# Moving the second net's down product to other PSUM banks, and rearranging the low halves around the rank passes

**Profiler page.** One profiled execution on the slowest core, in us unless ns is written; L12 is line 12 of the kernel. 1 busy time (PEld: TensorE's weight loads), 2 busy tenths in 40 slices (PEclk: granted clock), 3 DMA queues, 4 the chain that ended last, 5 costly groups with the idle time before them and its releaser, 6 DMA issues.

```text
span 402.5 us, 5705 instructions; the slowest of 8 cores (398.5 to 402.5 us)
## 1 busy us (share of the span) xinstructions
PE 383.8 (95%) x2321; PEld 339.8 (84%) x2321; DVE 278.5 (69%) x399; ACT 247.0 (61%) x249; POOL 226.9 (56%) x101
## 2 busy tenths in 40 slices
PE   6799999999999999999999999969996999999995
PEld 5588888988888999999999999958874876888884
DVE  4886221469898979799989977995999345356204
ACT  3576443598688688898978879876732334433300
POOL 1686447567866765775576585574744242455313
PEclk9899999999999999999999999969998999999999
DMA  7967555565555564655555555625552654655402
GB/s 215 304 182 223 178 178 175 195 206 182 190 178 186 184 205 159 188 179 170 195 165 201 161 194 173 181 81 192 182 201 63 195 160 158 209 186 181 158 0 104
DMA packets 20186, 70.62 MB, mean 175 GB/s; under 512 B 2240, under 2 KB 2496, under 8 KB 20160
## 3 DMA queue, kind: packets, MB, share of 16 engines
q1 hardware_dynamic: 20160, 70.26, 54.5%
HBM read 69.21 MB, written 1.05 MB: 175 GB/s over the span
## 4 chain that ended last, share of the span: by engine, by line
PE 76%; DVE 11%; DMA 6%; ACT 5%; issue 1%; SPq 1%; DVEq 0%
PE ps L406 9%; PE ps L408 9%; PE ps L407 9%; PE ps L423 8%; PE ps L422 8%; PE ps L424 8%; PE ps L477 7%; PE ps L478 7%; PE ps L479 7%; DVE ranks L861 3%; ACT signs L602 3%; DMA w_raw<-w_ag 2%; PE ps L348 2%; ACT w_hi L548 2%; DVE below L823 1%; DMA w_raw<-w_b 1%
## 5 line engine op out<-in xcount | busy, mean ns | idle before, releaser
L679 POOL TENSOR_TENSOR w_lo<-w_raw,w_hi 128x1024 fp32r<-128x1024 f32 (+1 forms) x90 | 221.9, 2475 | 160.0 <-ACT w_hi L548 160.0
L548 ACT ACTIVATE w_hi<-w_raw 128x1024 fp32r<-128x1024 f32 (+1 forms) x131 | 136.0, 1050 | 99.7 <-DMA w_raw<-wd_a 38.0
L422 PE MATMUL ps<-xnT,w_hi 128*128 128x256 f32 x344 | 97.2, 282 | 0.0
L424 PE MATMUL ps<-xnT,w_lo 128*128 128x256 f32 x344 | 96.6, 281 | 0.0
L423 PE MATMUL ps<-xnT,w_hi 128*128 128x256 f32 x344 | 96.6, 281 | 0.0
L823 DVE TENSOR_SCALAR_CACHE_REDUCE below<-keys,cand 128x2752 uint8<-128x2752 f32 x31 | 95.2, 3070 | 0.0
L602 ACT ACTIVATE signs<-keys,cand 128x2752 bf16<-128x2752 f32 x31 | 80.0, 2580 | 0.1
L743 DVE TENSOR_TENSOR w_lo<-w_raw,w_hi 128x1024 fp32r<-128x1024 f32 (+1 forms) x41 | 68.2, 1680 | 17.0 <-ACT w_hi L548 16.8
L406 PE MATMUL ps<-w_hi,xnT 128*128 128x512 f32 (+1 forms) x176 | 65.5, 372 | 0.0
L422 PEld LDWEIGHTS ps<-xnT,w_hi 128*128 128x128 f32 x344 | 65.3, 190 | 0.0
L408 PE MATMUL ps<-w_hi,xnT 128*128 128x512 f32 (+1 forms) x176 | 65.2, 371 | 0.0
(11 more groups left out here) (108 smaller groups left out, 386.2 us busy)
## 6 DMA issues: line engine op xcount, KB each, us to landing
w_raw<-w_b SPq DMA_DIRECT2D x43, 512.0 KB, 4.7
w_raw<-wd_b SPq DMA_DIRECT2D x22, 512.0 KB, 3.5
w_raw<-wd_a SPq DMA_DIRECT2D x22, 512.0 KB, 3.9
w_raw<-w_ag SPq DMA_DIRECT2D x20, 512.0 KB, 5.8
w_raw<-w_au SPq DMA_DIRECT2D x20, 512.0 KB, 4.7
x_res<-x SPq DMA_DIRECT2D x4, 256.0 KB, 5.6
w_raw<-w_ag_rest SPq DMA_DIRECT2D x2, 384.0 KB, 3.7
w_raw<-w_au_rest SPq DMA_DIRECT2D x2, 384.0 KB, 3.8
```

The source lines that it names most:

```text
L422: pe.matmul(dst, hi, xnT[:, 0, k, :], start=(k == 0), stop=False)
L424: ins = pe.matmul(dst, lo, xnT[:, 0, k, :], start=False, stop=(k == KC - 1))
L548: act.activation(w_hi[q][:, 0:w], w_raw[q][:, 0:w], ACT.Copy).then_inc(hi_act, 1)
L679: pool.tensor_tensor(w_lo[q][:, 0:w], w_raw[q][:, 0:w], w_hi[q][:, 0:w].bitcast(F32), ALU.subtract).then_inc(lo_pool, 1)
```

**Timings so far.**

| what | value |
|---|---|
| profiled execution | 404.32 us; span of its slowest core 402.5 us (398.5 to 402.5) |
| TensorE busy | 383.8 us (95%) |
| VectorE, ScalarE, GpSimd busy | 278.5, 247.0, 226.9 us |
| granted TensorE clock, 260 to 280 us | 0.83 |
| granted TensorE clock, 280 to 300 us | 1.00 |
| granted TensorE clock, 300 to 310 us | 0.83 |
| starts of two down products, apart | 0.43 us at 265.45 to 270.7 us, 0.23 us after 271.8 us |

**Task.**

```python
xn = layernorm(x)                                   # x: 2048 tokens x 1024
# first net ("a"): the half of the gate values smallest in magnitude becomes zero
s = silu(xn @ Wg_a.T)                               # 2048 x 2752
s[rows, top_k(-abs(s), 1376)] = 0
a = (s * (xn @ Wu_a.T)) @ Wd_a.T
# second net ("b"): a plain gated net
b = (silu(xn @ Wg_b.T) * (xn @ Wu_b.T)) @ Wd_b.T
out = x + a * silu(b)
```

**Patch.** The down product of the second net moves from banks 0, 1, 4, 5 to banks 4 to 7, so TensorE waits at its start for parts 0 to 8 of the hidden values and for all six turn groups to be split, and not for part 9. The last turn moves from tile slot 86 to 82, the others by up to four slots. VectorE takes the low halves of tiles 94 and 97 in place of 97 and 99; the second rank pass moves from step 94 to 95 and its keep pass from 96 to 97. Both silus of the second net's result are put ahead of the high half that ScalarE makes in that step. `B_PIECES` and `OUT_PIECES` give (token tile, columns, bank).

```diff
--- before.py
+++ after.py
@@ -56,7 +56,7 @@
 
 TURNS = SLABS
 TURN_BANK = 6
-COVER_BANKS = (2, 6, 7)
+COVER_BANKS = (0, 1, 2)
 ZERO_BANK = 3
 
 
@@ -73,22 +73,24 @@
 WARM = 12
 
 
-B_PIECES = [(0, slice(0, BANK), 0), (0, slice(BANK, H), 1), (1, slice(0, BANK), 4), (1, slice(BANK, H), 5)]
-OUT_PIECES = [(0, slice(0, BANK), 0), (0, slice(BANK, H), 1), (1, slice(0, BANK), 4),
-              (1, slice(BANK, BANK + BANK // 2), 5), (1, slice(BANK + BANK // 2, H), 3)]
+B_PIECES = [(0, slice(0, BANK), 4), (0, slice(BANK, H), 5), (1, slice(0, BANK), 6), (1, slice(BANK, H), 7)]
+OUT_PIECES = [(0, slice(0, BANK), 4), (0, slice(BANK, H), 5), (1, slice(0, BANK), 6),
+              (1, slice(BANK, BANK + BANK // 2), 7), (1, slice(BANK + BANK // 2, H), 3)]
+
 
 LONG_PIECES = 3
 STORE_ORDER = (0, 1, 3, 2, 4)
 
 
-LO_DVE = tuple(range(3, 22, 2)) + tuple(range(25, 95, 5)) + (97, 99) + tuple(range(101, 131, 2))
+LO_DVE = tuple(range(3, 22, 2)) + tuple(range(25, 91, 5)) + (94, 97) + tuple(range(101, 131, 2))
 
 
 assert SLAB_TILES == 4 and 2 * TAIL == P and NT == 2 and 2 * K_ZERO == I and NJ % 2 == 0
 assert BD0 + 2 < MASK_SLOT < AD0
 
 
-TURN_SLOT = [A_TILES * 2 + 8 * g + 4 for g in range(TURNS - 1)] + [BD0 - 1]
+TURN_SLOT = [48, 55, 62, 69, 76, 82]
+
 
 COVER_SLOT = [AD0 - LAST] * 3 + [AD0 + 3, AD0 + 5, AD0 + 9]
 
@@ -489,7 +491,8 @@
                               start=False, stop=False)
 
 
-            pe.wait_ge(hid_b_ready, PARTS - 2)
+            pe.wait_ge(hid_b_ready, PARTS - 3)
+            pe.wait_ge(hid_a_split, TURNS)
             for c in range(NJ - LAST):
                 weights(BD0 + c)
                 pe.wait_ge(hid_b_ready, part_of(c) + 1)
@@ -617,7 +620,7 @@
                     act.wait_ge(bd_mm, 1)
                 else:
                     act.wait_ge(tiles_done, AD0)
-                act.activation(silu_g[:, t, :], ps[:, 4 * t:4 * t + 2, :], ACT.Silu).then_inc(g_ready, 1)
+                act.activation(silu_g[:, t, :], ps[:, 4 + 2 * t:6 + 2 * t, :], ACT.Silu).then_inc(g_ready, 1)
 
 
             act.wait_ge(consts, 1)
@@ -650,6 +653,7 @@
                 if m == AD0:
 
                     silu_g_of(0)
+                    silu_g_of(1)
                 if m + LEAD < TILES:
                     hi(m + LEAD)
                 if m - 1 in ROUND_SLOT:
@@ -658,8 +662,6 @@
                     signs_of(DVE_T)
                 if m == MASK_SLOT + 2:
                     signs_of(ACT_T)
-                if m == AD0:
-                    silu_g_of(1)
 
         @block.gpsimd
         def _(pool):
@@ -921,9 +923,9 @@
                     mask_ranks(DVE_T, 0)
                 if m == MASK_SLOT + 3:
                     mask_keep(DVE_T, 0)
-                if m == MASK_SLOT + 4:
+                if m == MASK_SLOT + 5:
                     mask_ranks(ACT_T, 1)
-                if m == MASK_SLOT + 6:
+                if m == MASK_SLOT + 7:
                     mask_keep(ACT_T, 1)
```

**Estimate beforehand.** TensorE was taken to bound the kernel. 6 to 7.5 us won by tile 101, less up to 1.6 us for a slow stretch, plus most of 0.9 us for silu, summed to about 6.5 us: 397.6 us, range 395.3 to 400.8.

**After the run.** Change in run time: -1.1%.

The kernel takes 399.55 us (median of 4 runs, 398.98 to 399.70) against 403.78 us beside it: the ratio is 0.9885, 95% interval 0.9861 to 0.9909, or about 4.2 us less. That is inside the predicted range and about two thirds of the 6.5 us that were summed. All times here are of executions in which no die ran at a lower clock than the other.

What follows compares the result with a forecast made beforehand.

Steps and rivals of the forecast that it cites:

- What bounds the stretch: Whole kernel: TensorE bounds it, busy 95% of the span; only its waits and the 1.2 GHz stretches behind them can be won.
- The first wait goes: Start of the second net's down product: the 3.3 us wait for part 9 and its slow stretch go.
- The size of that step: First wait of 3.3 us plus some 2.5 us of slow products: about 6 us earlier for tile 87.
- the second wait: TensorE's later wait, ended by low half 99 at 305.8 us before; about 5 us of waiting stay after the change.
- The decision of the search comes 5 us earlier: Last search decision: tile 87's end frees a ring slot for ScalarE's last search pass; from 278.44 to near 273.5 us.
- The chain from there to the low halves: VectorE after the decision: low half 101, behind the second keep pass, there at 305.4 to 307 us; TensorE at 300.6.
- a slow stretch: Around tile 101: up to 1.6 us off the 6 to 7.5 us won if the slow stretch falls behind that tile.
- The silu ahead of the high half: Second net's result: putting silu ahead of ScalarE's high half takes off most of 0.9 us.

**Why the gain was 4.2 us and not 6.5.**

**What bounds the stretch: right.** The forecast was that only TensorE's waits, and the slow products behind them (at 1.2 GHz, starting 0.43 us apart where it is 0.23 at 2.4 GHz), could be won. TensorE is busy 95% of the span, and the time moved with these waits.

**The first wait goes: right, and it is the main cause of the measured gain.** Before the change, at the start of the second net's down product, TensorE stood still for 2.5 us on seven cores and 3.3 us on the slowest, until VectorE had come through a 3.07 us search pass to the low half of part 9 of the hidden values. Afterwards TensorE did not wait there. With only the new banks, the start condition and the turn slots the kernel took 399.33 us (ratio 0.9873), as fast as with the full change (0.9885); with only the low halves and mask steps rearranged it took 404.04 us (0.9988). The turn slots are part of this: the full change with the old turn slots makes TensorE wait 7.0 us there for the last turn group, and the kernel takes 408.6 us.

**The size of that step: read from one core.** The forecast took the first wait and its slow products, 3.3 and 2.5 us, from the slowest core. In the same execution three of the eight cores (3, 6 and 7) had no slow products behind that wait. On core 1 the whole account is: 2.5 us of the first wait gone, the second wait 4.3 to 5.3 us, and 9 products starting 0.4 to 0.5 us apart in place of 19, about 10 x 0.2 = 2.0 us; together 3.5 us, and its span fell by 3.1 (399.9 to 396.8). On the slowest core the span fell by 5.3 us (402.5 to 397.2). Neither is the 4.2 us by which the kernel time fell: one pair of executions is not enough to size this term.

**The decision of the search comes 5 us earlier: right on the slowest core, with its reason.** It was forecast at 273.5 us and came at 273.76, from 278.44, and ScalarE's wait of 5.14 us for a weight tile ahead of its last search pass was gone. On the median core it moved by 2.1 us only (275.8 to 273.7).

**The chain from there to the low halves: this step failed.** The forecast took VectorE's instruction times from before the change and carried them over as if they were VectorE's own. It placed most of the remaining wait of about 5 us at tile 101; the wait fell wholly at tile 97, 5.3 to 5.4 us long, with 9 to 14 slow products behind it. Tile 101 was forecast to start 6 to 7.5 us earlier, less up to 1.6 us for a slow stretch; it started 4.2 us earlier on the slowest core (313.0 to 308.8 us). That the size of the wait came out near the forecast is luck, since it was forecast for another tile.

From the decision to the end of low half 97 it took 17.3 us before (278.44 to 295.76) and 21.3 us after (273.76 to 295.04). The inserted low half of tile 94 is 1.2 us of this, and about 3 us came because VectorE's instructions now fell on more of GpSimd's subtractions of 2.4 us. Over their shortest times they took 1.9 us before and 5.0 us after: the subtraction of tile 94 took 3.25 us where it is 1.2 at its shortest, and the keep of 64 columns 2.22 us where it is 0.19. This is the main cause of the gain that stayed away on TensorE's path. That these waits are GpSimd's is shown by taking its work away: with six of its subtractions cut to 32 columns (the rest of these low halves left out), the same VectorE chain took 16.4 us, TensorE's wait for low half 97 shrank to 0.6 us on the slowest core, and the kernel took 392.9 us, 6.6 us less. That takes away all of the 5.0 us and the slow stretch with them, not only the 3 us that the forecast missed, so how much of the missing 2.3 us (6.5 summed, 4.2 measured) these 3 us make up is argued from the durations and not measured by a run. The other side agrees: with the low halves of tiles 94 and 97 moved from VectorE to GpSimd the kernel took 403.0 us, clearly more than the 399.6 us after the change; with that of tile 94 alone it took 401.0 us, on the edge of the noise.

The Trainium skill, page "SBUF — State Buffer", sections "SBUF: two separate sides" and "Who interferes with whom", says that VectorE and GpSimd arbitrate for a shared pair of ports, that the one that starts first holds it for its whole instruction, and that on VectorE's side this concerns instructions in a two-port mode, or with two SBUF inputs while GpSimd reads SBUF. The trace agrees for two inputs: the keep of 64 columns, with two SBUF inputs, grew from 0.19 to 2.22 us, about one subtraction of GpSimd (2.42 us), while the scan, whose second input lies in PSUM, stayed at 5.89 us. The first rank instruction has one input and grew as well (0.86 to 3.03 us); no run here shows in which mode it ran.

**The silu ahead of the high half: not shown.** The forecast took most of 0.9 us for it. That wait existed only on the slowest core of the profiled execution before the change. With the new banks and turn slots but the silus in their old order, the longest wait for a silu was 0.3 us and the kernel was as fast as after the full change, so in the time its worth cannot be told from nothing.

**What stays open.** With the new banks and turn slots alone the typical core was faster than after the full change, which also rearranges low halves, mask steps and silus, and the cores were less even. The median core's span was 395.5 to 396.2 us in the four executions, against 396.5 to 396.9, while the slowest core's went up to 398.3 us, against 397.9; in the profiled one the products around the wait at tile 97 started about 1.3 us less apart on seven cores, but one core waited twice and set the time. On the old banks the rearrangement lowered the median core's span by about 1 us. What it does to the kernel time the runs don't settle: the ratios overlap.

**What to carry to other kernels.**

Where VectorE and GpSimd share work near the critical path, price a VectorE pass by its shortest duration in the trace plus the waits for GpSimd that its new place brings, and compare equal instructions for unequal times. Moving work from VectorE to GpSimd can lengthen VectorE's chain: two subtractions moved cost 3.4 us of kernel time here (399.55 to 402.97). And read a wait on every core before summing it: the slowest core's 3.3 us and 0.9 us were not the typical core's. One profiled execution is a sample, too: its median core spanned 399.8 us before the change, where 21 others averaged 401.0.

**What was not expected of the hardware.**

- The wait of VectorE for GpSimd shows as duration and not as idle time: the same subtraction of 128 x 1024 took 1.2 or 3.25 us, the same rank instruction 0.86 or 3.03 us, and VectorE read as busy for 37.07 of the 38 us between 262 and 300 us after the change.
- One wait doesn't clear the way: when GpSimd ran four subtractions back to back, with the low half of tile 94 moved to it, two keep instructions in a row took 2.25 and 3.67 us (0.19 and 1.59 at their shortest), so each lost about 2.1 us.
- A TensorE wait of 2.5 us was followed by products at 1.2 GHz (0.43 us apart) on cores 0, 1, 4 and 5, and on cores 3, 6 and 7 it was not, in one and the same execution of the kernel before.
